# Sharing a table lookup between GpSimd and VectorE beside an attention

**Trace summary.** The page is one execution under the profiler, slowest core; times in us unless marked ns, Lnnn a source line. Parts: engine busy times, 40 slices in busy tenths (PEclk is TensorE's granted clock), DMA queues, the critical chain, the costliest instruction groups (busy, mean ns, idle before and its releaser), DMA issues. The chain is left out here.

```text
span 929.5 us, 18090 instructions
## 1 busy us (share of the span) xinstructions
PE 837.8 (90%) x6672; PEld 535.8 (58%) x6672; DVE 689.0 (74%) x1023; ACT 521.6 (56%) x955; POOL 359.3 (39%) x294
## 2 busy tenths in 40 slices
PE   3999999999999999989999999995589899999994
PEld 3854333333333333333687887975586578888783
DVE  5789999999999999961466565679974665444376
ACT  4321787877778777877542235437473334555342
POOL 5430444357434743493102000027856631343300
PEclk9975999999999999999999998996956799999998
DMA  6595122222222222000390000001051231333342
GB/s 223 204 245 191 37 53 51 49 48 49 48 50 49 49 49 49 15 15 19 88 224 1 1 1 12 1 1 57 5 218 65 76 73 52 109 108 110 106 144 69
DMA packets 59511, 69.97 MB, mean 75 GB/s; under 512 B 24768, under 2 KB 46400, under 8 KB 59040
## 3 DMA queue, kind: packets, MB, share of 16 engines
q1 hardware_dynamic: 55272, 58.28, 23.8%
q0 software_dynamic: 3408, 9.38, 2.8%
q10 hardware_dynamic: 744, 1.15, 0.4%
HBM read 40.06 MB, written 26.62 MB: 72 GB/s over the span
## 5 line engine op out<-in xcount | busy, mean ns | idle before, releaser
L671 ACT ACTIVATE probs_t<-psum 128x512 f32<-128x512 f32 x512 | 271.8, 601 | 106.6 <-PE psum L771 104.1
L685 DVE TENSOR_REDUCE row_max<-psum 128x1 f32<-128x1024 f32 x256 | 298.7, 1215 | 13.4 <-PE psum L755 13.2
L612 POOL TENSOR_TENSOR lut_sum<-lut_sum,lut_tmp 128x1072 f32<-128x1072 f32 x60 | 151.0, 2516 | 169.2 <-DVE lut_tmp L710 168.5
L755 PE MATMUL psum<-KS,QS 48*128 48x512 f32 x512 | 184.8, 465 | 15.4 <-DVE row_max L685 15.1
L771 PE MATMUL psum<-QS,KS 50*128 50x512 f32 x512 | 196.8, 459 | 1.0 <-ACT probs_t L671 1.0
L771 PEld LDWEIGHTS psum<-QS,KS 50*128 50x128 f32 x512 | 83.2, 186 | 137.2 <-ACT probs_t L671 133.4
L783 PE MATMUL psum<-probs_t,VS 128*32 128x512 f32 x1024 | 140.6, 608 | 8.2 <-ACT o_sb L553 8.2
L755 PEld LDWEIGHTS psum<-KS,QS 48*128 48x128 f32 x512 | 81.2, 197 | 68.5 <-DVE row_max L685 60.8
L2242 POOL DMA_INDIRECT y_rows<-y_slot,ids x39 | 37.5, 962 | 82.7 <-ACT y_slot L2301 82.7
L710 DVE TENSOR_SCALAR lut_tmp<-lut_idx,lut 128x1072 f32<-128x1072 int32 x60 | 48.2, 805 | 10.1 <-POOL lut_sum L612 10.1
L783 PEld LDWEIGHTS psum<-probs_t,VS 128*32 128x32 f32 x1024 | 23.8, 108 | 44.9 <-ACT probs_t L671 35.6
(11 more groups left out here) (300 smaller groups left out, 1846.9 us busy)
## 6 DMA issues: line engine op xcount, KB each, us to landing
KS<-k_rows SPq DMA_DIRECT2D x31, 192.0 KB, 4.5
QS<-q_rows SPq DMA_DIRECT2D x31, 192.0 KB, 5.0
x_rows<-zero_rows SPq DMA_DIRECT2D x1, 4992.0 KB, 18.2
x_slot<-x_rows SPq DMA_DIRECT2D x39, 128.0 KB, 2.1
m_raw<-experts_w SPq DMA_DIRECT2D x2, 2432.0 KB, 12.5
q_rows<-part SPq DMA_DIRECT2D x8, 512.0 KB, 8.9
y_token<-y_rows SPq DMA_DIRECT2D x8, 512.0 KB, 7.8
x_tok<-x SPq DMA_DIRECT2D x4, 512.0 KB, 7.6
```

What stands on the lines that cost most here:

```text
L612: nc.gpsimd.tensor_tensor(wsum[:, c % 2, :], wsum[:, c % 2, :], wtmp[:, slot % 2, :], ALU.add).then_inc(lut_add, 1)
L671: nc.scalar.activation(pt[:, k % NPT, :], ring(k)[:], ACT.Exp, scale=float(E) ** -0.5).then_inc(p_ready, 1)
L685: nc.vector.tensor_reduce(mx[:, n % 2, col:col + 1], m.psum[:, 2 * (k % 2):2 * (k % 2) + 2, :], AX_XY, ALU.max).then_inc(max_done, 1)
L755: mm = nc.tensor.matmul(MX[k % 2][h][:], QS[n % NQK][rows(g, NROW), st * P:(st + 1) * P], KS[n % NQK][rows(g, NROW), h * BLK:(h + 1) * BLK ...
```

**Starting point.**

| what | before |
| --- | --- |
| profiled execution: its own time | 931.3 us |
| span of the profile | 929.5 us |
| busy share of the span: TensorE, VectorE, ScalarE, GpSimd | 90%, 74%, 56%, 39% |
| busy in 160 to 200 us (middle of the attention): TensorE, VectorE, ScalarE, GpSimd | 37.94, 39.29, 32.03, 16.33 us of 40 |
| busy in 400 to 420 us: the same | 17.70, 12.06, 14.69, 18.09 us of 20 |
| busy in 420 to 440 us: the same | 19.78, 2.31, 15.40, 7.64 us of 20 |
| last row maximum ends | 408.0 us |
| last weighted sum begins | 446.2 us |

**Computes.**

```python
xn = layernorm(x)                                  # x: 2 x 1024 x 256
q, k, v = rope(xn @ W_Q.T), rope(xn @ W_K.T), xn @ W_V.T   # 16 heads, 8 key/value heads
s = softmax(q k / sqrt(256)) v @ W_O.T
gate, up = xn @ lut[gate_idx].T, xn @ lut[up_idx].T        # each index: 688 x 256, values 0..15
g = silu((silu(gate) * up) @ lut[down_idx].T)              # down_idx: 256 x 688
x = x + s * g
# the second layer (a recurrent mixing and a routed feed-forward) follows, unchanged
```

**Patch.** Pieces 0 to 2 (all of gate and up) are looked up in 13.6 head groups, 3.5 values in each. Seven of the sixteen values (1, 3, ..., 13) are compared on GpSimd into a buffer of its own and added there; the other nine are compared on VectorE as before and added by GpSimd. Piece 3 is compared and added wholly on VectorE after the last row maximum, in a chain that alternates comparisons and sums. The copies to the high parts move to other places of ScalarE's stream, the low part of piece 2 moves from GpSimd to VectorE, and two reciprocals of the last groups move into or behind the chain of piece 3.

```diff
+    ON_POOL = (1, 3, 5, 7, 9, 11, 13)
+    ON_DVE = tuple(v for v in range(LUT) if v not in ON_POOL)
+    SHARED_LOOK = (NPIECE - 1) * LUT
+    LOOKED = [min(SHARED_LOOK, -(-SHARED_LOOK * (n + 1) * 10 // 136)) for n in range(NG)]
+    def looks(n):
+        return range(LOOKED[n - 1] if n else 0, LOOKED[n])
+    def dve_looks(c, v):
+        return c * len(ON_DVE) + ON_DVE.index(v) + 1
...
     def look_add(pool, k):
...
+        if v in ON_POOL:
...
+            if before >= 1:
+                pool.wait_ge(lut_add, before)
+            nc.gpsimd.tensor_scalar(ptmp[:], idx[:, c * PIECE:(c + 1) * PIECE], float(v), lut[:, v:v + 1],
+                                    ALU.is_equal, ALU.mult).then_inc(lut_own, 1)
+            pool.wait_ge(lut_own, own)
+            if v == 1:
+                pool.wait_ge(lut_prod, dve_looks(c, 0))
+            term = ptmp[:]
+        else:
+            pool.wait_ge(lut_prod, dve_looks(c, v))
+            pool.wait_ge(lut_add, before)
+            term = wtmp[:, dve_looks(c, v) % 2, :]
+        nc.gpsimd.tensor_tensor(wsum[:, c % 2, :], wsum[:, c % 2, :], term, ALU.add).then_inc(lut_add, 1)
...
-            for k in range(4 * n, 4 * n + 4 if n < NG - 2 else LUT * NPIECE if n == NG - 2 else 0):
+            if n in (6, 10):
+                low_part(pool, n // 4 - 1)
+            ks = looks(n)
+            turn_after = (0 if ks[0] % LUT in ON_POOL else 1) if ks else None
+            for at_k, k in enumerate(ks):
                 look_add(pool, k)
-                if n + 1 < NG and k == 4 * n + 1:
+                if at_k == turn_after and n + 1 < NG:
                     max_parts(pool, n + 1)
...
+    HIGH_AT = ((5, 16), (9, 16), (NG - 2, 4), (NG - 1, 28))
...
-                if n == NG - 1 and i == NTT * NJ // 2:
-                    take_high(act, NPIECE - 1)
+                if (n, i) in HIGH_AT:
+                    take_high(act, HIGH_AT.index((n, i)))
...
+        def last_look(v):
...
+            nc.vector.tensor_scalar(wsum[:, c % 2, :] if v == 0 else wtmp[:, v % 2, :], idx[:, c * PIECE:], float(v),
+                                    lut[:, v:v + 1], ALU.is_equal, ALU.mult).then_inc(last_prod, 1)
+        def last_sum(v):
+            dve.wait_ge(last_prod, v + 1)
+            if v >= 2:
+                dve.wait_ge(last_add, v - 1)
+            s = wsum[:, (NPIECE - 1) % 2, :]
+            nc.vector.tensor_tensor(s, s, wtmp[:, v % 2, :], ALU.add).then_inc(last_add, 1)
+        def low_cols(c):
+            cols = slice(c * PIECE, (c + 1) * PIECE)
+            dve.wait_ge(f_hi, c + 2)
+            nc.vector.tensor_tensor(m.fl[:, cols], wsum[:, c % 2, :], m.fh[:, cols], ALU.subtract).then_inc(f_lo, 1)
...
-                if n < NG - 2 and i % 4 == 0:
-                    look_up(4 * n + i // 4)
-                elif n == NG - 2 and i % 2 == 1:
-                    look_up(4 * n + i // 2)
...
+                if i % 4 == 1 and i // 4 < len(looks(n)) and looks(n)[i // 4] % LUT in ON_DVE:
+                    look_up(looks(n)[i // 4])
+        low_cols(NPIECE - 2)
+        last_look(0)
+        last_look(1)
+        for v in range(2, LUT):
+            last_look(v)
+            last_sum(v - 1)
+            if v == 8:
+                invert(dve, NG - 3)
+        last_sum(LUT - 1)
+        invert(dve, NG - 2)
+        low_cols(NPIECE - 1)
```

More of the change, by code:

```diff
@@ L463, in attention_stage @@
     pt = at("probs_t", [P, NPT, BLK], F32, b); b += NPT * BLK * 4
+    ptmp = at("lut_own", [P, m.PIECE], F32, b); b += m.PIECE * 4
+    assert b <= m.p0 + 34304
     b = m.p0 + 34304
@@ L487, in attention_stage @@
         sem(n) for n in ("lut_in", "idx_in", "lut_prod", "lut_add", "f_hi", "f_lo"))
+    lut_own, last_prod, last_add = sem("lut_own"), sem("last_prod"), sem("last_add")
+    ON_POOL = (1, 3, 5, 7, 9, 11, 13)
[6 more added lines that the diff above has]
+        return c * len(ON_DVE) + ON_DVE.index(v) + 1
     mx_zero = sem("mx_zero")
@@ L607, in look_add @@
             return
[L608 to L613, removed]
+        before = c * (LUT - 1) + v - 1
+        if v in ON_POOL:
+            own = c * len(ON_POOL) + ON_POOL.index(v) + 1
+            if own == 1:
+                pool.wait_ge(lut_in, 16)
+                pool.wait_ge(idx_in, 32)
+            if before >= 1:
[11 more added lines that the diff above has]
+        nc.gpsimd.tensor_tensor(wsum[:, c % 2, :], wsum[:, c % 2, :], term, ALU.add).then_inc(lut_add, 1)
     def low_part(pool, c):
@@ L637, in attend_gpsimd @@
         for n in range(NG):
-            for k in range(4 * n, 4 * n + 4 if n < NG - 2 else LUT * NPIECE if n == NG - 2 else 0):
+            if n in (6, 10):
[3 more added lines that the diff above has]
+            for at_k, k in enumerate(ks):
                 look_add(pool, k)
-                if n + 1 < NG and k == 4 * n + 1:
+                if at_k == turn_after and n + 1 < NG:
                     max_parts(pool, n + 1)
+            if not ks and n + 1 < NG:
+                max_parts(pool, n + 1)
             if n % 4 == 1 and n > 4:
-                low_part(pool, n // 4 - 1)
                 normalize(pool, n // 4 - 1)
@@ L647, in take_high @@
         cols = slice(c * PIECE, (c + 1) * PIECE)
-        act.wait_ge(lut_add, (c + 1) * (LUT - 1))
+        if c < NPIECE - 1:
+            act.wait_ge(lut_add, (c + 1) * (LUT - 1))
+        else:
+            act.wait_ge(last_add, LUT - 1)
         nc.scalar.activation(m.fh[:, cols], wsum[:, c % 2, :], ACT.Copy).then_inc(f_hi, 1)
+    HIGH_AT = ((5, 16), (9, 16), (NG - 2, 4), (NG - 1, 28))
     def attend_scalar(act):
@@ L654, in attend_scalar @@
         for n in range(NG):
[L655 to L661, removed]
+            if n == 2:
+                act.wait_ge(m.wo_in, 16)
+                nc.scalar.activation(m.woh[:], m.wo[:], ACT.Copy).then_inc(f_hi, 1)
             for i in range(NTT * NJ):
@@ L703, in look_up @@
                 dve.wait_ge(idx_in, 32)
-            slot = c * (LUT - 1) + v - 1
-            if v >= 1 and slot >= 2:
-                dve.wait_ge(lut_add, slot - 1)
+            done = dve_looks(c, v)
             if v == 0 and c >= 2:
                 dve.wait_ge(f_lo, c)
-            nc.vector.tensor_scalar(wsum[:, c % 2, :] if v == 0 else wtmp[:, slot % 2, :], idx[:, cols], float(v),
-                                    lut[:, v:v + 1], ALU.is_equal, ALU.mult).then_inc(lut_prod, 1)
+            if ON_DVE.index(v) >= 3:
+                dve.wait_ge(lut_add, c * (LUT - 1) + ON_DVE[ON_DVE.index(v) - 2])
+            elif v >= 1 and c >= 1:
+                dve.wait_ge(lut_add, c * (LUT - 1))
+            nc.vector.tensor_scalar(wsum[:, c % 2, :] if v == 0 else wtmp[:, done % 2, :], idx[:, cols], float(v),
+                                    lut[:, v:v + 1], ALU.is_equal, ALU.mult).then_inc(lut_prod, 1)
+        def last_look(v):
+            c = NPIECE - 1
+            if v == 0:
+                dve.wait_ge(f_lo, c)
+                dve.wait_ge(lut_add, c * (LUT - 1))
+            if v >= 3:
+                dve.wait_ge(last_add, v - 2)
+            nc.vector.tensor_scalar(wsum[:, c % 2, :] if v == 0 else wtmp[:, v % 2, :], idx[:, c * PIECE:], float(v),
[10 more added lines that the diff above has]
+            nc.vector.tensor_tensor(m.fl[:, cols], wsum[:, c % 2, :], m.fh[:, cols], ALU.subtract).then_inc(f_lo, 1)
         for i in range(NST + AHEAD):
@@ L716, in attend_vector @@
                 turn_max(0)
-        for n in range(NG):
+        for n in range(NG - 1):
             for i in range(NST):
@@ L723, in attend_vector @@
                         turn_max(k // NST)
+                elif n == NG - 2 and k == NG * NST:
+                    break
                 if i == 12 and n >= 1:
                     invert(dve, n - 1)
-                if n < NG - 2 and i % 4 == 0:
-                    look_up(4 * n + i // 4)
-                elif n == NG - 2 and i % 2 == 1:
-                    look_up(4 * n + i // 2)
[L730 to L733, removed]
+                if i % 4 == 1 and i // 4 < len(looks(n)) and looks(n)[i // 4] % LUT in ON_DVE:
[11 more added lines that the diff above has]
+        low_cols(NPIECE - 1)
     def attend_tensor(pe):
```

**After the run.** Run time went up by 1.4%.

The changed kernel takes 941.74 us (median of 10 runs, 938.85 to 943.48) against 929.21 us for the kernel before in the same comparison: a ratio of 1.0139, 95% interval 1.0117 to 1.0162, 12.5 us slower. The profiled execution took 941.65 us, its span is 939.8 us.

A forecast was written before the change was run, and what follows sets the result against it. The TensorE-ScalarE loop was expected to hold the pace, VectorE running almost level, so little of VectorE's freed 23 us would be gained: 929.3 less some 5.5 gives 923.8 us, range 912 to 931.

The forecast's parts named there:

- its sum: Whole kernel: 929.3 us less some 5.5 us gives the predicted 923.8 us.
- a third to a half of TensorE's 10 us of waits: Before the last row maximum: of TensorE's 10.1 us standing still for VectorE, some 4 us would likely be gained.
- the loop of scores, exponentials and weighted sum: TensorE and ScalarE alternating before the last row maximum: 2.65 us a round, reads no row maximum, expected to hold the pace.
- The named gains: Some 4 us from TensorE's direct waits, about 1 us from the last two groups, where a comparison waits for GpSimd.
- GpSimd had room: Before the last row maximum: GpSimd idles more than half of the stretch, so it can take added work.
- The rival, comparisons held by GpSimd: GpSimd holds many of VectorE's 27 comparisons a microsecond or two, stopping TensorE; late tail; about 936 us; slower 0.12.
- the table's last piece just fits behind the last row maximum: VectorE's tail from 408 us: 34.7 us of work, last sum near 441.5 us, about 1 us to spare.

**Why the prediction was wrong.**

The forecast was 923.8 us, faster; measured were 941.7 us, 12.5 us slower than before. The main cause is that GpSimd instructions hold comparisons of VectorE: a comparison that starts while certain GpSimd instructions run is done only when they have ended. Three comparisons, normally 0.77 us, took 1.95, 3.05 and 1.95 us; TensorE stood up to 2.81 us for the row maximum behind one, and its clock then averaged 0.55 over 11.5 us. With GpSimd's low parts (its subtractions) and normalizations (its multiplications of the finished attention output) moved by about a head group, so that no comparison was held, and all else kept, the kernel took 933.7 us, 1.0045 times the kernel before in place of 1.0139: some 8 us of the loss. The step of the prediction that failed by most is that its sum had no term for these holds.

- **That VectorE's freed time would bring a third to a half of TensorE's 10 us of waits: wrong.** No run shows a gain. VectorE was 22 us less busy over 313 us, and a head group without a hold took 22.05 us instead of 21.92. With 22 of VectorE's 27 comparisons cut to 32 columns the kernel took 929.5 us, though TensorE's waits for row maxima between 120 and 400 us were 4.2 us there against 10.1 before; with all 48 on VectorE, behind even row maxima as before the change and clear of GpSimd, it took 927.3 us. Both are the time before within their intervals (0.9995 and 0.9984). The reading that the loop of scores, exponentials and weighted sum sets the pace fits this; the step that failed was to hope for a part of the waits all the same. A wait that the loop covers is no gain when it goes. (The named gains, some 4 us and about 1, come to 5 us, where the sum took off 5.5; and a head group before took 21.92 us, not 21.5.)
- **That the place of a comparison between the row maxima was not priced at all: the second cause.** The change put them behind odd row maxima instead of even ones, in the count of VectorE's program. With all 48 comparisons on VectorE and no holds this one difference is 940.3 against 927.3 us, 0.27 us for each. In the changed kernel it is the likely cause of the remaining 4 us (1.0045 of the kernel with the holds removed). That is not shown by the time: at 0.27 us each its 27 comparisons would cost 7.3 us, more than what is left, and with the places put back beside GpSimd's comparisons three new holds of 1.9 us ate the gain (932.6 us). Head groups without a hold did come back from 22.0 to 22.6 us to 21.6 to 22.2.
- **That GpSimd had room because it idled more than half of the stretch: wrong in size and in kind.** It was busy for 162 of 313 us before, just over half, and for 215 after; its comparison takes 3.92 us, five times VectorE's 0.77. Behind its low parts and a normalization it was busy for 6.90 of 7 us ahead of the longest hold.
- **The rival, comparisons held by GpSimd, was named, with 936 us, and given too little weight: slower had a chance of 0.12.** It also lacked the fall of TensorE's clock. The stop at 237 us lengthened its round by 2.6 us (5.25 against 2.65); the three rounds behind it, most of them at the lower clock, took 3.44, 4.06 and 4.42 us where the calm ones take 2.65, 2.65 and 3.28, 3.3 us more. The trace before had shown such holds, 2.37 us at 222.36 us and 1.90 us at 400.73 us, neither with a fall of the clock. TensorE waited no longer than 0.41 us at a time for the row maxima behind the first and 1.05 us behind the second:

```profile
222.36 2.37 DVE L710 TENSOR_SCALAR lut_tmp<-lut_idx,lut 128x1072 f32<-128x1072 int32 x1
...
227.05 0.49 PE L755 MATMUL psum<-KS,QS 48*128 48x512 f32 x1 [0.41 <-DVE row_max L685]
```

- **That the table's last piece just fits behind the last row maximum: right.** Its last sum ends at 451.2 us, 31.9 us behind the last row maximum where 33.5 were forecast, and ScalarE's copy that needs it starts at 454.4. The stretch from the last row maximum to the end is 1 us shorter than before.

The Trainium skill says in "SBUF — State Buffer", section "SBUF: two separate sides", that VectorE in certain modes and GpSimd share a pair of ports as an exclusive lock: whichever starts first keeps it for its whole instruction, and "the other fully blocks". The traces agree: the comparison of 3.05 us ended 0.58 us after the GpSimd addition beside which it had begun, and in the kernel with all comparisons on VectorE one that had begun beside a GpSimd subtraction of 2.47 us took 3.03 us. The row maxima, which read from PSUM, kept their 1.22 us beside GpSimd's work.

**What to carry to other kernels.**

Work moved from VectorE to GpSimd is worth only what the path that sets the pace gives back, and it brings holds: before such a move, write down when each GpSimd instruction runs, and keep VectorE's comparisons out of those times. Where two engines alternate through a small ring of buffers, ask which of the ring's slots the other engine's program needs first, and put extra work ahead of the slot that stands last. A stop of a few microseconds on TensorE can cost as much again through its clock (here 2.6 us in the round of the stop and 3.3 us in the three behind it), so look at the granted clock behind the longest waits and not only at its mean.

**What the runs showed of the hardware that was not expected.**

- A comparison of 32 columns that meets a GpSimd addition or normalization takes 1.32 to 1.38 us against a median of 0.23 us: it too ends only when the GpSimd instruction has ended (324.15 to 325.52 us beside an addition that ends at 325.48).
- TensorE's granted clock fell from 1.00 to 0.50 behind stops of 2.81 us (for 10.3 us) and 1.12 us (for 3.4 us; weighted sum at 325.65 us: 1.94 us), in a stretch in which TensorE was busy for some nine tenths of the time. The longest single stop does not decide it: behind stops of 1.10 us in the same kernel, 1.13 us with most comparisons cut to 32 columns and 1.05 us in the kernel before it stayed at 1.00, and with the places of the comparisons put back it fell to 0.50 for 6.8 us where no wait for a row maximum was longer than 0.40 us. Why it falls in one case and not in the other stays open.
- A GpSimd comparison with a multiplication takes 3.92 us for 128x1072 elements and a GpSimd addition of two operands of that size 2.48 us: on GpSimd the instruction with fewer inputs was the slower one.
